# Layer 0's experts in a two-layer ViT tower: units of two blocks, routing in two halves, three stages with their loops written out

**Profile.** One profiled execution on the slowest core, in us unless ns is written; L12 is line 12 of the kernel. 1 busy time (PEld: TensorE's weight loads), 2 busy tenths in 40 slices (PEclk: granted clock), 3 DMA queues, 4 the chain that ended last, 5 costly groups with the idle time before them and its releaser, 6 DMA issues. The chain is left out here.

```text
span 1004.9 us, 18688 instructions
## 1 busy us (share of the span) xinstructions
PE 775.2 (77%) x6201; PEld 528.8 (53%) x6201; DVE 591.3 (59%) x1294; ACT 402.1 (40%) x719; POOL 344.6 (34%) x297
## 2 busy tenths in 40 slices
PE   6927389948898999937999967724206999999991
PEld 5516236633333333325777745513204999999991
DVE  2365846636666664565999974474633555555553
ACT  0332224425455544444777744321122333333330
POOL 4020500003232322341666670057772333333331
PEclk9869589958899989977999998755557999999996
DMA  9310033300000000004444530030161110110106
GB/s 272 88 48 6 1 45 46 38 1 1 1 0 1 1 1 1 0 8 64 63 69 62 72 43 1 0 127 27 38 204 31 27 28 24 27 29 24 27 15 131
DMA packets 134721, 42.44 MB, mean 42 GB/s; under 512 B 119022, under 2 KB 130414, under 8 KB 134638
## 3 DMA queue, kind: packets, MB, share of 16 engines
q1 hardware_dynamic: 123950, 34.29, 17.9%
q0 software_dynamic: 4608, 4.79, 1.4%
q10 hardware_dynamic: 6096, 2.47, 1.0%
HBM read 22.05 MB, written 7.96 MB: 30 GB/s over the span
## 5 line engine op out<-in xcount | busy, mean ns | idle before, releaser
L1320 POOL DMA_INDIRECT outs<-x_yg,x_yid x80 | 76.8, 960 | 152.5 <-DVE x_yg L1421 140.3
L1380 PE MATMUL PS<-w,x_hid 128*128 x960 | 126.0, 270 | 0.6 <-DVE x_xs L1410 0.6
L1334 ACT ACTIVATE x_sil<-PS 128x512 f32<-128x512 f32 x120 | 71.7, 597 | 131.7 <-PE PS L1366 131.5
L1380 PEld LDWEIGHTS PS<-w,x_hid 128*128 128x128 f32 x960 | 119.4, 191 | 4.4 <-issue 0.8
L1792 POOL TENSOR_TENSOR d_hwo<-d_tq,d_wb 128x512 f32<-128x512 f32 (+1 forms) x40 | 52.0, 1299 | 154.2 <-ACT d_wb L1745 100.4
L1365 PE MATMUL PS<-x_xs,whi 128*128 128x256 f16 x440 | 103.1, 274 | 1.0 <-DVE x_xs L1410 1.0
L1671 DVE TENSOR_TENSOR d_tq<-d_sil,PS 128x512 f32<-128x512 f32 (+2 forms) x88 | 60.4, 686 | 72.4 <-ACT d_sil L1737 63.5
L1366 PE MATMUL PS<-x_xs,wlo 128*128 128x256 f16 x440 | 102.7, 273 | 0.0
L1429 DVE TENSOR_TENSOR x_hid<-x_sil,PS 128x512 f32<-128x512 f32 x80 | 55.1, 688 | 67.2 <-ACT x_sil L1334 67.1
L1737 ACT ACTIVATE d_sil<-PS 128x512 f32<-128x512 f32 (+2 forms) x88 | 52.6, 598 | 87.8 <-PE PS L1507 87.8
L1117 POOL DMA_INDIRECT rows<-ROW,r_pos x64 | 66.6, 1041 | 26.4 <-issue 18.6
(11 more groups left out here) (309 smaller groups left out, 1598.5 us busy)
## 6 DMA issues: line engine op xcount, KB each, us to landing
KB<-in_w SPq DMA_DIRECT2D x8, 704.0 KB, 5.2
KB<-e_kq SPq DMA_DIRECT2D x72, 64.0 KB, 2.8
VBE<-e_vs SPq DMA_DIRECT2D x36, 128.0 KB, 3.7
IM<-in_x SPq DMA_DIRECT2D x8, 512.0 KB, 10.9
x_xt<-rows SPq DMA_DIRECT2D x41, 66.0 KB, 2.0
KB<-c_kq SPq DMA_DIRECT2D x64, 32.0 KB, 2.1
KB<-outs SPq DMA_DIRECT2D x8, 256.0 KB, 5.0
w<-in_w SPq DMA_DIRECT2D x1, 1536.0 KB, 7.8
```

The source lines that it names most:

```text
L1320: nc.gpsimd.indirect_dma_start(out=out_dram, out_offset=bass.IndirectOffsetOnAxis(ap=yid[:, a, b:b + 1], axis=0), in_=yg[:, a, b, :], in_o ...
L1334: nc.scalar.activation(sil[:, q % PAIRS], PS[:, 2 * (q % PAIRS), :], ACT.Silu, scale=1.0 / WSCALE).then_inc(sil_ok, 1)
L1380: last = nc.tensor.matmul(PS[:, outputs(n), b * C:(b + 1) * C], hid_t[0:rows, q % PAIRS, v * ETOK + b * P:v * ETOK + (b + 1) * P], w2[0:ro ...
```

**Timings so far.**

- three runs: 1010.34, 1010.13, 1004.42 us; median 1010.13
- the profiled execution: 1006.75 us, span 1004.9 us
- mean granted TensorE clock: 0.859 of full speed
- busy over the span: PE 775.2, DVE 591.3, ACT 402.1, POOL 344.6 us
- 116 to 196 us, attention of layer 0: PE 72.19, DVE 48.77, POOL 1.88 us busy
- 210.6 us: first instruction of the dense stage (ScalarE's square)
- 229.6 us: first `up` matmul
- 427 us: about the end of the stage
- 434 to 600 us, attention of layer 1: PE 141.76, DVE 140.25, ACT 105.86, POOL 97.55 us busy

**Task.**

```python
# _L0_ffn_ref, after its attention; C = 64, NE = 8, TOPK = 2, HID = 170
x = x + y @ wo.T
flat = _rmsnorm(x, ln2_w).reshape(-1, Cx)
probs = softmax(flat @ router_w.T, axis=-1)
tp, ti = top_k(probs, TOPK)
tp = tp / (sum(tp, axis=-1, keepdims=True) + 1e-09)
weights = sum(tp[..., None] * one_hot(ti, NE), axis=1)
out = zeros_like(flat)
for e in range(NE):
    hh = silu(flat @ w1[e].T) * (flat @ w3[e].T)
    out = out + weights[:, e:e + 1] * (hh @ w2[e].T)
return x + out.reshape(Bx, Tx, Cx)
```

**Modification.**

- A step is now a unit of two blocks (six units a group, the last of one block). Each of the two has banks, a SiLU tile and counters of its own. The two spreading products of a unit are issued one behind the other, the second with its 16 rows on partitions 64 to 79 (`LEFT`); for this the transposed weights have 80 rows, with zeros between. `down` is two units behind.
- All eight groups' features are transposed and split ahead of the loop. Routing is in two halves of 16 token tiles, the first ahead of the loop, the second at units 1 to 8. The loop first waits for all features.
- Logits are fp16 products of the split features with router weights in a high and a low part, in place of fp32 products of `fT`. The copy `fT` is gone. `second`, `pair`, `share` and `norm` are chains of four, three, four and two small VectorE operations like those of `first`, on 16 tiles of 8 at a time. The first choice is taken from the shifted logits, not from the probabilities.
- The RMS norm of the first 28 of 32 tiles moves into the attention stage before it: squares and scaling on GpSimd, two VectorE operations a unit. The last four tiles are done at the start of the dense stage.
- The `Fori` loops of the linear attention, layer 1's attention and the output stage are written out by Python loops, and their waits compare with constants.

```diff
-            counts = [eng.snap(eng.to_reg(n)) for n in waits[1::2]]
-            eng.wait_ge(consts_ok, 1)
-            for what, n in zip(waits[0::2], counts):
+            for what, n in zip(waits[0::2], waits[1::2]):
                 eng.wait_ge(what, n)
 
...
-                    with dve.Fori(0, NG // NB) as it:
+                    for it in range(NG // NB):
...
+                    def mean_square(n):
+                        m = ssq[:, n * UT:(n + 1) * UT]
+                        dve.wait_ge(sqr_ok, n + 1)
+                        nc.vector.tensor_reduce(m, sqr[:, n % 2], op=ALU.add, axis=AX.X).then_inc(ssq_ok, 1)
+                        dve.wait_ge(ssq_ok, n + 1)
+                        nc.vector.tensor_scalar(m, m, 1.0 / C, RMS_EPS, ALU.mult, ALU.add).then_inc(var_ok, 1)
...
+                        if n >= 2:
+                            mean_square(n - 2)
...
+                    def square(n):
+                        x2 = X2[:, n * UT:(n + 1) * UT]
+                        pool.wait_ge(x2_ok, n + 1)
+                        if n >= 2:
+                            pool.wait_ge(ssq_ok, n - 1)
+                        nc.gpsimd.tensor_tensor(sqr[:, n % 2], x2, x2, ALU.mult).then_inc(sqr_ok, 1)
+                    def scale(n):
+                        part = slice(n * UT, (n + 1) * UT)
+                        pool.wait_ge(var_ok, n + 1)
+                        nc.gpsimd.tensor_tensor(rstd[:, part], ssq[:, part], NHALF[:, 0:UT], ALU.pow).then_inc(rstd_ok, 1)
+                        pool.wait_ge(rstd_ok, n + 1)
+                        pool.wait_ge(h_ok, n + 1)
+                        nc.gpsimd.tensor_tensor(X2[:, part], X2[:, part], bc(rstd[:, part], C), ALU.mult).then_inc(f_ok, 1)
                     clear_behind()
+                    for n in range(NU - FEATURES_LEFT // UT):
+                        square(n)
+                        if n >= 1:
+                            scale(n - 1)
+                    scale(NU - FEATURES_LEFT // UT - 1)
+                    pool.wait_ge(f_ok, NU - FEATURES_LEFT // UT)
 
...
+                def blocks(u):
+                    g, m = divmod(u, UG)
+                    return [(v, 2 * m + v, u if v == 0 else g * (NB0 - UG) + m) for v in range(2) if 2 * m + v < NB0]
+                def ahead(u, v):
+                    return u if v == 0 else u // UG * (NB0 - UG) + u % UG
 
                 @block.tensor
                 def _(pe):
-                    def up(s):
-                        g, j = divmod(s, NB0)
+                    def up(u, v, j, i):
+                        g = u // UG
                         at, rows = BLOCKS0[j]
-                        tok = slice(g % 2 * GTOK, (g % 2 + 1) * GTOK)
-                        if j == 0:
+                        if u == 0 and v == 0:
+                            pe.wait_ge(xs_ok, NG)
+                        if v == 0 and u % UG == 0:
                             pe.wait_ge(xs_ok, g + 1)
...
+                        for bank, col, free, ok in ((v, at, sil_ok[v], up1_mm[v]), (2 + v, ALL0 + at, t_ok[v], up3_mm[v])):
+                            if i >= 1:
+                                pe.wait_ge(free, i)
+                            nc.tensor.matmul(PS[0:rows, bank, :], WHI0[:, col:col + rows], xs[:, tok[g]], start=True, stop=False)
+                            nc.tensor.matmul(PS[0:rows, bank, :], WLO0[:, col:col + rows], xs[:, tok[g]],
                                              start=False, stop=True).then_inc(ok, 1)
-                        if j == 0:
+                    def spread(u):
+                        g = u // UG
+                        if u % UG == 0:
                             pe.wait_ge(wT_ok, g + 1)
...
+                        if u == 0:
+                            pe.wait_ge(shift_ok, 2)
+                        if u >= 1:
+                            pe.wait_ge(hwe_ok, u)
+                        if ahead(u, 1) >= 1:
+                            pe.wait_ge(wb_ok, ahead(u, 1))
+                        for v, j, i in blocks(u):
+                            at, rows = BLOCKS0[j]
+                            k0 = v * LEFT
+                            last = nc.tensor.matmul(PS[0:rows, 4 + v, :], SEL0[k0:k0 + 2 * NE, at:at + rows], wT[k0:k0 + 2 * NE, tok[g]],
+                                                    start=True, stop=True)
...
+                    def turn(g):
+                        if g >= 4:
+                            pe.wait_ge(xs_ok, g - 3)
+                        if (g + 1) * GT > NT - FL:
+                            pe.wait_ge(f_ok, 4)
                         for t in range(GT):
-                            last = nc.tensor.transpose(PS[0:C, MISC, t * P:(t + 1) * P], X2[:, p * PT + hf * GT + t], ident)
+                            last = nc.tensor.transpose(PS[0:C, g % 4, t * P:(t + 1) * P], X2[:, g * GT + t], ident)
                         last.then_inc(zT_mm, 1)
 
...
+                    def logits(h):
+                        pe.wait_ge(rw_ok, 4)
+                        for g in range(h * HG, (h + 1) * HG):
+                            pe.wait_ge(xs_ok, g + 1)
+                            for t in range(g * GT, (g + 1) * GT):
+                                for k2 in range(2):
+                                    last = nc.tensor.matmul(PS[:, 4 + h, (t - h * HT) * NE:(t - h * HT + 1) * NE], xs[:, t * P:(t + 1) * P], rw[:, k2],
+                                                            start=(k2 == 0), stop=(k2 == 1))
                         last.then_inc(lg_mm, 1)
 
...
+                    for g in range(HG):
+                        turn(g)
                     logits(0)
...
+                    for g in range(HG, NG):
+                        turn(g)
+                    logits(1)
+                    for g in range(HG):
+                        weights(g)
+                    for u in range(NU + LAG):
+                        g, at = divmod(u, UG)
+                        if u < NU:
+                            for v, j, i in blocks(u):
+                                up(u, v, j, i)
+                                if v == 0:
+                                    spread(u)
+                        if u >= LAG:
+                            down(u - LAG)
+                        if at == 3 and 1 <= g < NG:
+                            fold(g - 1)
+                        if at in (4, 5) and g in (2, 3):
+                            weights(HG + 2 * (g - 2) + at - 4)
...
+                    def router_weights():
+                        nc.vector.tensor_copy(rw32[0:C], RW[:, 0, :]).then_inc(rw_ok, 1)
+                        nc.vector.tensor_copy(rw32[C:P], RW[:, 0, :]).then_inc(rw_ok, 1)
+                        dve.wait_ge(rw_ok, 2)
+                        nc.vector.tensor_scalar(rw[:, 0], rw32[:], WSCALE, None, ALU.mult).then_inc(rw_ok, 1)
+                        dve.wait_ge(rw_ok, 3)
+                        stt(out=rw[:, 1], in0=rw32[:], scalar=WSCALE, in1=rw[:, 0], op0=ALU.mult, op1=ALU.subtract).then_inc(rw_ok, 1)
+                    def last_mean_square():
+                        dve.wait_ge(f_ok, 1)
+                        red(fsum[:], sqr[:], op=ALU.add, axis=AX.X).then_inc(step_ok, 1)
+                        taken[0] += 1
+                        dve.wait_ge(step_ok, taken[0])
+                        nc.vector.tensor_scalar(fsum[:], fsum[:], 1.0 / C, RMS_EPS, ALU.mult, ALU.add).then_inc(f_ok, 1)
+                    def shift(h):
+                        lg = PS[:, 4 + h, 0:HT * NE].rearrange("p (t e) -> p t e", e=NE)
+                        dve.wait_ge(lg_mm, h + 1)
+                        step(red(mx[:, h], lg, op=ALU.max, axis=AX.X))
+                        tt(sh[:, h], lg, bc(mx[:, h], NE), ALU.subtract).then_inc(shift_ok, 1)
+                        dve.wait_ge(shift_ok, h + 1)
+                    def first(h):
+                        step(stt(out=w[:, h], in0=sh[:, h], scalar=0.0, in1=over(k("first"), HT), op0=ALU.is_equal, op1=ALU.mult))
+                        step(red(wm[:, h], w[:, h], op=ALU.max, axis=AX.X))
+                        step(tt(one1[:, h], w[:, h], bc(wm[:, h], NE), ALU.is_equal))
...
+                    def parts(h):
+                        half = wh[:, h * HT:(h + 1) * HT]
+                        step(nc.vector.tensor_copy(half[:, :, 0:NE], wf[:, h]))
+                        step(tt(half[:, :, NE:2 * NE], wf[:, h], half[:, :, 0:NE], ALU.subtract))
+                        nc.vector.tensor_copy(half[:, :, LEFT:], half[:, :, 0:2 * NE]).then_inc(wh_ok, 1)
...
+                    nc.vector.memset(wh[:], 0.0).then_inc(zero_ok, 1)
+                    dve.wait_ge(zero_ok, 1)
+                    router_weights()
+                    last_mean_square()
+                    for g in range(HG):
+                        low(g)
+                    shift(0)
+                    first(0)
+                    for g in range(HG, HG + 2):
+                        low(g)
+                    second(0)
```

(132 more changed lines are left out.)

298 lines of the change are left out of this document (72 added, 226 removed).

**Estimate beforehand.** TensorE was taken to bound the loop of layer 0's experts, which should lose 34 us; less 3 for the prologue and 1.5 for attention 0, plus 2 for written-out loops, about 31 us less: 979 us, between 966 and 993.

**After the run.** Run time went down by 4.1%.

The kernel takes 968.17 us (median of four runs, 966.60 to 968.30) against 1010.24 us before (four runs, 1004.42 to 1010.82). The ratio is 0.9592, 95% interval 0.9556 to 0.9629. The profiled executions took 1006.75 us before and 968.04 us after, with spans of 1004.9 and 966.2 us. So the traces account for 38.7 us of the 42.1 us between the medians; the rest is that the traced execution of before was one of the quicker ones.

What follows compares the result with a forecast made beforehand.

Steps and rivals of the forecast that it cites:

- The pairing of the spreading products: Layer 0's expert loop: paired products on partitions 0 and 64 run side by side; 40 visits of 0.41 us save 16 us.
- Logits and turns: Layer 0's expert loop: logits, turns and their entries move into the prologue, taking some 12 us with waits off the loop.
- The idle time of routed stretches: Layer 0's expert loop: most of TensorE's idle 2.5 us in each of three routed stretches goes, about 7 us.
- The prologue: Before the expert loop: all eight groups' features and half the routing, one step after another, about 22 to 23 us, 3 more.
- The norm moved into the attention: Attention 0: two new VectorE operations for each of 14 units cost perhaps 1.5 us, as TensorE bounds it.
- The written-out loops: Writing loops out saves some 2 us; in attention 1 VectorE is busy and its loop overhead hides.
- the way to the other side: Spreading products don't overlap, prologue grows 20 us, written-out code stalls attention 15 us: near 1012 us; slower by over 1% 0.02.

**Why the prediction was right, and which of its terms were not.**

**The main cause.** The forecast was 979 us, within 966 to 993, by a shorter loop in layer 0's experts, which TensorE sets; measured were 968.17 us. The loop went from 199.2 to 161.5 us. Two parts were shown by runs: with the three routings inside the loop left out of the old kernel, its loop took 176.3 us, so they cost it 22.9 us; with a spreading product for each block put back into the new kernel, its loop took 173.7 us, so the pairing is worth 12.2 us. Together that is 35.1 of the 37.7 us, if the two can be added: one was taken from the old loop and one from the new. The other 2.6 us are near what the six turns (transpositions of the features on TensorE) cost in the old loop (0.46 us each from start to start, 2.8 us), less what the new loop still does for its second half; no run separates those.

**Luck in the sum.** The forecast took 16 us for the pairing, 12 for logits and turns and 7 for idle time off the loop, 35 in all, put down as 34. The first two were 3.8 and 3.6 us too high, and a cost of 8.5 us, the fallen clock, was not in it. The loop came out within 4 us because these errors go opposite ways.

**The pairing of the spreading products** was forecast at 16 us, as 40 visits of 0.41 us that run side by side. (The starts that it names give 0.31 + 0.32 - 0.21, which is 0.42.) They do run side by side: two take 0.32 us, and with the second moved to the same partitions as the first they take 0.54 us and the loop 171.2 us. The visit was priced too high, because the saved one of each pair stands before `down`, which starts 0.31 us behind `up` anyway. It costs 0.31 us. The Trainium skill, page "TensorEngine Tiling (Array Packing)", section "Tiling Modes", says that different tiles of the array, which are tied to partitions, can run matmuls in parallel, and that a change of the tiling mode drains TensorE. The trace agrees with the first by the overlap above. It is in line with the second, with 0.31 us from start to start where the shape changes against 0.21 to 0.22 us between equal ones, but no run here shows that a drain is the cause.

**Logits and turns** were forecast at 12 us. In the old loop each of three logits costs 1.87 us from start to start and each of six turns 0.46 us, 8.4 us together. The step that was mis-sized is the waits and entries that the forecast added to the 5.8 and 3.8 us of busy time, which run into the next product's.

**The idle time of routed stretches** was forecast at 7 us, and TensorE's idle time in the loop went from 8.1 to 1.7 us, 6.4 less. This term was right.

**The clock** is the term that the forecast lacked. It read the idle time from a routed stretch (TensorE busy 22.47 of 25 us) and left out the granted clock of that stretch, 0.91: the old loop ran 17 us behind parts of its routings at 1.2 GHz, with `up` matmuls of 0.63 us instead of 0.38, which costs 8.5 us. With the routing left out the loop ran at full clock after its start, and so did the changed kernel's. What TensorE had done before the falls was of two kinds: in two of three cases a wait of 1.71 us for the routed weights, in the third the 16 small fp32 products of the logits, with no wait. Why it fell behind some and not behind others stays open. With the pairing's 12.2 us, the 8.4, the 6.4 and the 8.5 us make 35.5 of the 37.7 us, an estimate, as they come from different traces.

**The table loads.** In the old loop each Exp among the SiLUs brings two table loads of 1.28 us on ScalarE. With a Copy in place of Exp the old loop took 190.1 us, 9.1 less: TensorE's idle time went from 8.1 to 5.1 us, and the time at half clock from 17 to 3.4 us. That the loads cause the falls is not shown, as the number of falls differs between traces of the same loop; the kernel's ratio of 0.9951 (0.9909 to 0.9993) allows between 1 and 9 us for all of it. In the changed kernel a swap put back into the loop cost 1.7 us of loop, 1.02 of it a wait of TensorE, and 0.75 us of the whole, which is not clear of the scatter. The Trainium skill, page "ScalarE: Activation LUTs", section "What ACT_TABLE_LOAD costs", gives about 1283 ns for a load, with which the traces agree, 1.28 us each. It adds a drain of about 1380 ns, 2.66 us for a switch; here the Exp starts 0.01 us behind the end of its load, and the next load 0.02 us behind the Exp, so a switch costs ScalarE 1.3 us.

**The prologue** was forecast 3 us longer, at 22 to 23 us, and is 2 us shorter: 17.1 us from its first instruction to the first `up`, where it was 19.1. The step that failed is the count of eight groups' operations one after another. The first turn starts at once, where the old one waited 4.05 us for the norm (210.56 to 214.61 us). The eight fp16 products of four token tiles' logits take 0.35 us, where the 16 fp32 ones of eight tiles took 3.58 us; the clearing of the weights' tile takes 1.12 us; and the norm of the first 28 tiles is done in the attention before. VectorE is busy 13.54 of the 17.1 us, and what TensorE and ScalarE do lies beside it.

**The norm moved into the attention** was forecast at 1.5 us more; from the end of the linear attention to the end of layer 0's it is 1.0 us more (109.3 and 108.3). In four traces with the old norm this stretch takes 107.6 to 108.3 us and in four with the new one 108.8 to 110.4 us, 1.6 us more in the mean, so the term was right. The two operations take 0.28 and 0.17 us on VectorE per unit and TensorE sets the pace there, as forecast.

**The written-out loops** were forecast at 2 us and are worth about 4 us: with only them changed the kernel took 1006.28 us beside 1011.06 us (ratio 0.9938, interval 0.9900 to 0.9975, which allows 2.5 to 10 us), and its trace has 3.7 us less in the stages behind the experts. Most is the output stage, 2.2 us, which the forecast had not looked at; layer 1's attention, with VectorE busy 140 of 166 us, gives 0.9 to 1.2 us, so its overhead was indeed nearly hidden.

**The spreading products not overlapping, a prologue 20 us longer, and attention held up by its instructions**, the way to the other side, did not happen in any of its three parts.

**The sum.** Against a forecast of about 31 us less, the traces show 38.7: 3.7 us more from the loop, 4.9 us more from the prologue, 2 us more from the written-out loops, and 3.5 us lost up to the end of the linear attention, which is scatter (below); the rest is under 1 us. The medians differ by 3.4 us more than the traces.

**What to carry to other kernels.**

A chain of small operations woven into a loop that TensorE sets costs more than its matmuls: here TensorE stood in order for the chain's end (5.1 us in three waits), and its clock fell behind such waits or behind the small logits products (8.5 us). Read the granted clock of a stretch as a term of the sum: 0.91 over 25 us is 4.5 us at half speed, which costs 2.25 us. Products of 16 rows shared their time when their operands stood on partitions 0 and 64 and they were issued back to back; price what is saved from start to start at its own place, as it is less beside another change of shape.

**What the runs showed of the hardware that was not expected.**

- The time at half clock differs between executions of the same instructions: behind its start the old expert loop had it from 271, 356 and 373 us in one trace and from 260, 277, 362 and 379 us in another. The falls of 271, 373, 277 and 379 us stand behind a wait of 1.7 us for the routed weights and hold 6.7 to 6.9 us at half clock each, those of 356, 260 and 362 us behind the logits and hold 3.4 us each. The second of the three routings had none in either trace. That the falls make the kernels' scatter is not shown: the old kernel spread over 1006.66 to 1018.65 us in 13 runs and the new one over 966.60 to 968.30 us in four, but the new one with both spreading products on the same partitions spread over 973.90 to 984.66 us.
- The linear attention took 24.1 to 28.2 us in eight traces, whether written out or not, with mean clocks of 0.93 at 24.1 and 0.72 at 28.2 us. A stage of that kind can hide or feign 4 us in a comparison of two traces.
- The trace has fp16 products with 8 columns and a 128x128 weight load start 0.025 us apart (eight in 0.35 us), where fp32 products with 8 columns and a 64x128 load took 0.22 us each at half clock and 0.12 us at full clock (16 in 1.95 us).
